# Turning round the first product of shared tiles, and reordering the loads ahead of the expert stage

## The diff under test

The first product of a pair tile is turned round: the transposed rows of one expert (64 columns) are the stationary side, 512 columns of its first matrix are streamed, and the two experts' products alternate between the two column halves of the array. The result has rows on partitions, so ScalarE and VectorE copy it out without bias, TensorE turns it back in eight transposes after the second product of the tile before, and the bias and ReLU follow on what was turned. The product waits for both first matrices before it starts; the slots of the ring are free after the plain copy. Ahead of the expert stage the queue of loads is reordered: of the early tiles' rows only two are loaded ahead of the second matrices instead of five, the third first matrix comes after the last second matrix, and the residual rows of the last four batches (`h_all` to `h_dram`) are stored during tiles 4 to 7.

```diff
...
 X_LEAD = 2
+KEEP_LATE, KEEP_AT = 12, 4
 W1_RING = 3
...
         second_rows = [place(f"second_rows{i}", [P, XW], at=a) for i in range(PAIRS)]
+        bias_act = place("bias_act", [P, 2, KF // 2], at=a)
+        plain_act = place("plain_act", [P, HIDDEN // 2], at=a)
         assert a[0] <= turn_at
...
         w2_short = [place(f"w2_short{i}", [P, W2_SIZE], at=a) for i in range(W2_SHORT)]
+        bias_dve = place("bias_dve", [P, 2, KF // 2], at=a)
+        plain_dve = place("plain_dve", [P, HIDDEN // 2], at=a)
         assert a[0] <= w2_at
...
             return 16 * sum(copies if pair(n) else 1 for n in range(i % X_RING, i + 1, X_RING))
+
+        def products(i):
+
+            return 2 * (i + 1) + 2 * sum(at <= i for at in PAIR_AT)
+
+        def evictions(i):
+
+            return i + 1 + sum(at <= i for at in PAIR_AT)
 
...
 
+            def keep_residual(b):
+                for rows in (slice(0, SPREAD), slice(SPREAD, LEN)):
+                    to = slice(b * LEN + rows.start, b * LEN + rows.stop)
+                    sp.dma_start(h_dram[to, :], h_all[rows, cols(b)]).then_inc(kept, 16)
+
             def keep_rows(b):
...
                     sp.dma_start(acc[to, :], hn_all[rows, hcols(b)]).then_inc(kept, 16)
-                    sp.dma_start(h_dram[to, :], h_all[rows, cols(b)]).then_inc(kept, 16)
+                if b < KEEP_LATE:
+                    keep_residual(b)
 
...
                 else:
-                    old, old_side = LOADS[j - W1_RING]
-                    if not pair(old) or old_side == 0:
-                        sp.wait_ge(h_ev_act, old + 1)
-                    if not pair(old) or old_side == 1:
-                        sp.wait_ge(h_ev_dve, old + 1)
+                    old, _ = LOADS[j - W1_RING]
+                    sp.wait_ge(h_ev_act, evictions(old) - (1 if pair(old) else 0))
+                    sp.wait_ge(h_ev_dve, evictions(old) - (1 if pair(old) else 0))
                 e = sp.value_load(slot_of(*LOADS[j]), min_val=0, max_val=EXPERTS - 1)
...
                     load_first_weights(0)
+                    load_first_weights(1)
                     sp.wait_ge(placed_early, 16 * TOP * EARLY_BATCHES)
-                    for i in range(X_FIRST):
-                        load_rows(i)
-                    load_first_weights(1)
-                    load_first_weights(2)
+                    load_rows(0)
+                    load_rows(1)
                 if n == BATCH - 1:
...
                     load_second_weights(0)
+                    load_rows(2)
+                if n == BATCH + 1:
+                    load_first_weights(2)
                 if due(n - 2):
...
 
+            load_rows(3)
+            load_rows(4)
             for i in range(W1_RING, TILES):
+                if i == KEEP_AT:
+                    sp.wait_ge(kept, 32 * (BATCH + KEEP_LATE))
+                if KEEP_AT <= i < KEEP_AT + BATCH - KEEP_LATE:
+                    keep_residual(KEEP_LATE + i - KEEP_AT)
                 if i == EARLY:
...
                 if i >= RING:
-                    pe.wait_ge(h_ev_act, i - RING + 1)
-                    pe.wait_ge(h_ev_dve, i - RING + 1)
+                    pe.wait_ge(h_ev_act, evictions(i - RING))
+                    pe.wait_ge(h_ev_dve, evictions(i - RING))
                 if pair(i):
...
                         pe.wait_ge(w1_in[j % W1_RING], 16 * (j // W1_RING + 1))
-                        for f in range(KF):
-                            for k in range(KD):
-                                at = k * HIDDEN + f * P
-                                mm = pe.matmul(hidden[i % RING][s][:, f * SHORT:(f + 1) * SHORT],
-                                               w1[j % W1_RING][:, at:at + P], xcol[i % RING][:, k, side(s)],
+                    for half in range(2):
+                        for k in range(KD):
+                            at = k * HIDDEN + half * HIDDEN // 2
+                            for s in range(2):
+                                mm = pe.matmul(hidden[i % RING][half][side(s), :], xcol[i % RING][:, k, side(s)],
+                                               w1[load_of(i, s) % W1_RING][:, at:at + HIDDEN // 2],
                                                start=(k == 0), stop=(k == KD - 1))
...
 
+            def turn_hidden(i):
+                for half, plain, evicted in ((0, plain_act, h_ev_act), (1, plain_dve, h_ev_dve)):
+                    pe.wait_ge(evicted, evictions(i) - 1)
+                    for f in range(KF // 2):
+                        mm = pe.transpose(hidden[i % RING][half][:, f * P:(f + 1) * P], plain[:, f * P:(f + 1) * P],
+                                          ident[:, :])
+                    mm.then_inc(h_mm, 1)
+
             def second_product(i):
...
                 dst = bank[4 - i % RING][:, 0:DIM]
-                pe.wait_ge(h_ev_act, i + 1)
-                pe.wait_ge(h_ev_dve, i + 1)
+                pe.wait_ge(h_ev_act, evictions(i))
+                pe.wait_ge(h_ev_dve, evictions(i))
                 if pair(i):
...
                 second_product(i - 1)
+                if i < TILES and pair(i):
+                    turn_hidden(i)
 
...
             for i in range(TILES):
-                act.wait_ge(h_mm, 2 * i + 1)
-                if i >= RING:
-                    act.wait_ge(y_mm2, i - RING + 1)
-                b1 = w1[load_of(i, 0) % W1_RING][:, KD * HIDDEN:W1_SIZE]
-                if not pair(i):
+                if pair(i):
+                    act.wait_ge(h_mm, products(i) - 3)
+                    for s in range(2):
+                        act.activation(bias_act[:, s, :],
+                                       w1[load_of(i, s) % W1_RING][:, KD * HIDDEN:KD * HIDDEN + KF // 2], ACT.Copy)
+                    act.activation(plain_act[:, :], hidden[i % RING][0][:, :], ACT.Copy).then_inc(h_ev_act, 1)
+                else:
+                    act.wait_ge(h_mm, products(i) - 1)
+                    if i >= RING:
+                        act.wait_ge(y_mm2, i - RING + 1)
+                    b1 = w1[load_of(i, 0) % W1_RING][:, KD * HIDDEN:W1_SIZE]
                     for f in range(KF // 2):
...
                                             ACT.Relu, bias=b1[:, f:f + 1])
-                else:
-                    for f in range(KF):
-                        op = act.activation(hcol[i % RING][:, f, side(0)],
-                                            hidden[i % RING][0][:, f * SHORT:(f + 1) * SHORT],
-                                            ACT.Relu, bias=b1[:, f:f + 1])
-                op.then_inc(h_ev_act, 1)
+                    op.then_inc(h_ev_act, 1)
                 if i + 1 < TILES:
...
                     scale_results(i - 1)
+                if pair(i):
+                    act.wait_ge(h_ev_act, evictions(i) - 1)
+                    act.wait_ge(h_mm, products(i) - 1)
+                    for f in range(KF // 2):
+                        for s in range(2):
+                            op = act.activation(hcol[i % RING][:, f, side(s)],
+                                                hidden[i % RING][0][:, f * P + s * SHORT:f * P + (s + 1) * SHORT],
+                                                ACT.Relu, bias=bias_act[:, s, f:f + 1])
+                    op.then_inc(h_ev_act, 1)
                 if i in (1, 2):
...
                 if i >= RING:
-                    dve.wait_ge(h_mm, 2 * (i - RING + 1))
+                    dve.wait_ge(h_mm, products(i - RING))
                 dve.tensor_copy(xcol[i % RING][:, :, :], bank[0][:, 0:DIM].rearrange(
...
 
+            def plain_hidden(i):
+                dve.wait_ge(h_mm, products(i) - 2)
+                for s in range(2):
+                    dve.tensor_copy(bias_dve[:, s, :],
+                                    w1[load_of(i, s) % W1_RING][:, KD * HIDDEN + KF // 2:W1_SIZE])
+                dve.tensor_copy(plain_dve[:, :], hidden[i % RING][1][:, :]).then_inc(h_ev_dve, 1)
+
             def columns_hidden(i):
-                dve.wait_ge(h_mm, 2 * i + 2)
+                dve.wait_ge(h_mm, products(i))
                 if i >= RING:
...
                 if pair(i):
-                    b1 = w1[load_of(i, 1) % W1_RING][:, KD * HIDDEN:W1_SIZE]
-                    for f in range(KF):
-                        op = dve.tensor_scalar(hcol[i % RING][:, f, side(1)],
-                                               hidden[i % RING][1][:, f * SHORT:(f + 1) * SHORT],
-                                               b1[:, f:f + 1], 0.0, ALU.add, ALU.max)
+                    dve.wait_ge(h_ev_dve, evictions(i) - 1)
+                    for f in range(KF // 2):
+                        for s in range(2):
+                            op = dve.tensor_scalar(hcol[i % RING][:, KF // 2 + f, side(s)],
+                                                   hidden[i % RING][1][:, f * P + s * SHORT:f * P + (s + 1) * SHORT],
+                                                   bias_dve[:, s, f:f + 1], 0.0, ALU.add, ALU.max)
```

(10 more changed lines are left out.)

## The program it belongs to

```python
def _L0_ffn_ref(tgt, Wr, br, W1, b1, W2, b2, gamma, beta):   # tgt (16, 113, 256), W1 (8, 1024, 256), W2 (8, 256, 1024)
    logits = jnp.einsum('bsd,ed->bse', tgt, Wr) + br
    top_v, top_i = jax.lax.top_k(logits, 2)
    top_w = jax.nn.softmax(top_v, axis=-1)
    router_w = jnp.sum(jax.nn.one_hot(top_i, n_exp) * top_w[..., None], axis=-2)
    h = jax.nn.relu(jnp.einsum('bsd,efd->bsef', tgt, W1) + b1)
    o = jnp.einsum('bsef,edf->bsed', h, W2) + b2
    tgt2 = jnp.einsum('bsed,bse->bsd', o, router_w)
    return _layer_norm(tgt + tgt2, gamma, beta)

h = _L0_tok_ref(x, L0_tok_W, L0_tok_b, L0_tok_pos_embd)
h = jnp.concatenate([h, txt], axis=1)
h = h + _L0_attn_ref(_layernorm(h), ...)          # Mamba-2: projections, scan over 113 steps, gate, W_out
h = h + _L0_ffn_ref(_layernorm(h), ...)
```

## Baseline

| | us |
|---|---|
| time, median of 3 runs (lowest, highest) | 469.08 (468.89, 469.14) |
| the profiled execution: its time, its span | 471.64, 469.5 |
| TensorE busy with matmuls, whole span | 413.8 (88%) |
| TensorE idle, 177.9 to 185.4, ahead of the second product of tile 0 | 7.5 |
| TensorE busy, 200 to 280 and 300 to 430 | 80.0 and 130.0 |
| granted clock, 180 to 200 and 280 to 300, share of full speed | 0.74 and 0.74 |
| granted clock, 200 to 280 and 300 to 430 | 1.00 |
| DMA share of the slices of 20 us, 200 to 420 | 0.55 to 0.99 |
| last indirect add lands | 443.0 |

### Its profile

One profiled execution on the slowest core, in us unless ns is written; L12 is line 12 of the kernel. 1 busy time (PEld: TensorE's weight loads), 2 busy tenths in 40 slices (PEclk: granted clock), 3 DMA queues, 4 the chain that ended last, 5 costly groups with the idle time before them and its releaser, 6 DMA issues.

```text
span 469.5 us, 9107 instructions
## 1 busy us (share of the span) xinstructions
PE 413.8 (88%) x2732; PEld 344.7 (73%) x2732; DVE 264.3 (56%) x964; ACT 171.9 (37%) x581; POOL 148.1 (32%) x119
## 2 busy tenths in 40 slices
PE   5999999999998883999999998999999999999000
PEld 4784566666665673899999998899989989988000
DVE  0696878888998882376624431342345545241096
ACT  1365977677776520031221211121312121211042
POOL 4140023345433652112221311134312423223274
PEclk9998999999999897899999995999999999999655
DMA  8903745744435999488789899848795698642344
GB/s 262 319 32 121 244 141 195 213 142 129 137 106 150 210 359 410 146 236 236 200 252 323 224 222 367 290 147 242 263 315 189 201 347 247 203 114 22 62 138 138
DMA packets 37362, 97.35 MB, mean 207 GB/s; under 512 B 5641, under 2 KB 23977, under 8 KB 30265
## 3 DMA queue, kind: packets, MB, share of 16 engines
q1 hardware_dynamic: 29092, 84.94, 55.6%
q0 software_dynamic: 6352, 10.29, 11.2%
q10 hardware_dynamic: 1872, 1.55, 1.1%
HBM read 81.39 MB, written 15.37 MB: 206 GB/s over the span
## 4 chain that ended last, share of the span: by engine, by line
PE 49%; DMA 31%; issue 7%; DVE 5%; SPq 4%; ACT 2%; POOL 1%; DVEq 0%; ACTq 0%; POOLq 0%
DMA acc<-yrow,xrow 20%; PE bank L831 10%; PE bank L805 9%; PE bank L646 6%; DMA w<-in_w 6%; PE bank L629 5%; PE bank L728 5%; DMA acc<-yrow,second_rows 4%; PE bank L717 2%; PE bank L573 2%; PE bank L794 2%; PE bank L609 1%; PE bank L621 1%; DVE stats L1694 1%; DVE h_end L1720 1%
## 5 line engine op out<-in xcount | busy, mean ns | idle before, releaser
L831 PE MATMUL bank<-w,hcol 128*128 x448 | 105.3, 390 | 7.5 <-issue 7.5
L805 PEld LDWEIGHTS bank<-xcol,w 128*128 128x128 f32 x896 | 103.9, 192 | 3.1 <-issue 2.0
L1813 POOL DMA_INDIRECT acc<-yrow,xrow x32 | 49.7, 1553 | 177.1 <-DMA acc<-yrow,xrow 88.5
L805 PE MATMUL bank<-xcol,w 128*128 128x128 f32 x896 | 105.2, 276 | 0.4 <-DVE rank L1343 0.4
L831 PEld LDWEIGHTS bank<-w,hcol 128*128 128x128 f32 x448 | 86.0, 197 | 18.9 <-issue 7.6
L1047 ACT ACTIVATE yrow<-bank,rate 128x256 f32<-128x256 f32 x32 | 15.2, 475 | 150.3 <-PE bank L831 127.8
L1438 DVE TENSOR_SCALAR hcol<-bank,w 128x128 f32<-128x128 f32 x112 | 31.5, 344 | 56.3 <-PE bank L805 56.2
L1445 DVE SCALAR_TENSOR_TENSOR yrow<-brow,rate,yrow 128x256 f32<-128x256 f32 x32 | 16.5, 514 | 58.6 <-ACT yrow L1047 58.6
L1061 ACT ACTIVATE hcol<-bank,w 128x128 f32<-128x128 f32 x112 | 32.0, 369 | 43.8 <-PE bank L805 37.5
L1788 POOL DMA_INDIRECT xg<-hn_all,numbers x32 | 36.8, 1149 | 25.9 <-ACT hn_all L1005 12.3
L728 PE MATMUL bank<-w_out,yt 128*113 128x256 f32 x128 | 33.0, 403 | 2.1 <-DVE yt L1254 2.0
(11 more groups left out here) (185 smaller groups left out, 535.5 us busy)
## 6 DMA issues: line engine op xcount, KB each, us to landing
w<-in_w SPq DMA_DIRECT2D x36, 1028.0 KB, 6.5
w<-in_w SPq DMA_DIRECT2D x8, 1024.0 KB, 8.2
w_short<-in_w SPq DMA_DIRECT2D x8, 1024.0 KB, 8.3
decs<-dec_dram SPq DMA_DIRECT2D x16, 452.0 KB, 4.3
xrow<-xg SPq DMA_DIRECT2D x28, 129.5 KB, 4.8
brow<-in_b SPq DMA_DIRECT2D x28, 128.0 KB, 4.7
h_end<-h_dram POOLq DMA_DIRECT2D x1, 1808.0 KB, 15.1
acc<-hn_all SPq DMA_DIRECT2D x16, 112.0 KB
```

Of the source, the lines that this page charges most:

```text
L805: mm = pe.matmul(dst, w1[j % W1_RING][:, at:at + P], xcol[i % RING][:, k, :], start=(k == 0), stop=(k == KD - 1))
L831: mm = pe.matmul(dst, hcol[i % RING][:, k, :], w2[:, bass.ds(e, 1), k * DIM:(k + 1) * DIM], start=(k == 0), stop=(k == KF - 1))
L1813: pool.indirect_dma_start(acc, bass.IndirectOffsetOnAxis(of[:, X_TOKEN:X_TOKEN + 1].bitcast(U32), 0), yrow[i % Y_RING][rows, :], None, com ...
```

## On the chip

New time over old: 0.9741, so faster.

| | before | after |
|---|---|---|
| time, median of 4 runs, us | 468.99 | 457.07 (455.16 to 457.95) |
| ratio to before, 95% interval | | 0.9741 (0.971 to 0.9772) |
| profiled execution: time, span, us | 471.64, 469.5 | 457.95, 455.8 |
| second product of tile 0 starts, us | 185.45 | 178.22 |
| TensorE ends its last product, us | 434.4 | 416.7 |

Each end is a start plus a duration of the rows: before, 427.37 + 7.07 for TensorE and 439.25 + 3.78 for the add; after, 409.59 + 7.07 and 425.88 + 3.71. TensorE gained 17.8 us, the last add 13.4. The profiled execution of before took 2.7 us more than the median and that of after 0.9 us more, so gains read between these two traces are about 1.8 us larger than those of the medians (11.9 us).

A forecast was written before the change was run, and what follows sets the result against it. It took the path to be bound by the last second matrix's load ahead of the expert stage, and by back-to-back indirect adds after about 337 us. Sum: 469 - 8 - 2.5 = 458.5 us, range 451 to 465.

The forecast's parts named there:

- Gain of the order: Ahead of the expert stage: new load order removes most of 7.5 + 3.1 us at tile 0's second product; 8 us counted.
- 2 to 3 us for the third first matrix: Ahead of the expert stage: the third first matrix, issued behind the last second matrix, may give back 2 to 3 us.
- A stall at tile 14: At tile 14, the second first matrix was already late and the product needs both, so that tile saves nothing.
- 2 MB fewer in front of the load: Before the last second matrix's load: about 2 MB taken away, 8 us, so it lands about when TensorE asks.
- The rate of 200 to 250 GB/s: Stretch ahead of the last second matrix: said to move 200 to 250 GB/s, making about 2 MB worth 8 us.
- Saving per pair: Pairs' first product: 8.1 us becomes 3.5 to 4 plus 0.9 to 1.8 for transposes; about 3.3 us saved, 13 in all.
- Tile 14 saves nothing: First pair tile: turned product needs both first matrices, the second was already late, so no saving there.
- Savings lost in the chain of adds: After about 337 us indirect adds run back to back; the later three tiles' savings mostly end there, 2 to 3 us counted.
- the last add lands 13 us after TensorE is done: End of the kernel before: the last indirect add was said to land 13 us after TensorE is done.
- 2.5 for the pairs: Pair tiles: part of their saving that reaches the end through the adds, counted as 2 to 3 us, 2.5 in the sum.

## Afterwards

### Why the prediction was right, and which of its sizes were not

The forecast was 458.5 us in 451 to 465, and the time came out at 457.07.

**Main cause: shown.** Most of the gain comes from the order of the loads ahead of the expert stage, not from the turned product of the pairs. With the new order alone the kernel took 460.62 us (ratio 0.9823); with the turned product alone 467.89 (0.9933); on that chip every execution of the first (458.75 to 463.53) was faster than every one of the second (464.28 to 471.64). The two ratios multiplied give 0.9757, and both together measured 0.9741. The order removes the idle time of TensorE ahead of tile 0's second product (7.5 us before, none after) and the reduced clock behind it: the next first product starts 10.1 us earlier.

**Gain of the order, counted at 8 us: mechanism right, size somewhat short.** I had taken off 2 to 3 us for the third first matrix, which is now loaded late; it gave nothing back, and the next first product started 10.1 us earlier, nearly the whole 7.5 us of idle time and 3.1 us of slow product that I had listed. At the end of the kernel the new order alone was worth 8.3 us by its ratio and 10.2 by the medians.

**A stall at tile 14, taken as a fixed loss: it was not.** Before, tile 14 (the first pair) waited 1.3 us and then took 7.09 us for half a product at half the clock; with the order alone there was no wait and full clock, and the product of tile 15 started 15.2 us earlier instead of 10.1. What decides this stall was not tested, but eight traces sort in one way. It stood in all four in which the 15 us read-back of the residuals was issued 11.6 to 12.2 us before TensorE was ready for tile 14: the kernel before, the turned product alone, and both kernels with twelve adds left out. It was missing in all four in which the read-back was issued 8.4 to 8.5 us ahead: the changed kernel, the order alone, and the two smaller changes of the order told of next. There tile 15 waited instead, 3.1 us in the changed kernel and 0.5 to 0.9 in the others. GpSimd issues the read-back behind the add of tile 10, and leaving twelve adds out of the changed kernel brought a stall of 4.8 us back. So the stall may go whenever the adds fall further behind TensorE, whatever brings that about; this is argued from the eight traces and not shown.

**The reason for the gain, "2 MB fewer in front of the load": only a part of it.** With the same bytes in front, but the three first matrices issued ahead of the rows, the idle time fell from 7.5 to 3.0 us and the kernel took 466.72 us (0.9941). The queue of SyncE spends 2.2 us on the rows of one tile and waits for nothing there. With five tiles in a row and one large load ahead of them, the DMA engines moved 220 GB/s from 150 to 160 us; with three large loads ahead they moved 338, and with two, as in the changed kernel, 297. Taking one matrix away from the front brought the idle time only to 5.8 us (467.4 us, 0.9952), where the old order showed 6.5 to 7.5. So issue time was the missing part of the mechanism. The rate of 200 to 250 GB/s by which I turned 2 MB into 8 us was a misreading as well: the kernel before moved 161 to 220 GB/s from 150 to 165 us and 370 to 412 from 165 to 185, and at the latter 2 MB are 5 us (an estimate from these rows). That the 8 us came out near was in part luck. In the changed kernel the last second matrix was issued at 164.23 us instead of 169.22, and no second matrix took more than 10.4 us to land instead of 15.03. So it was there by 174.6 us, at least 3.6 us before TensorE asked for it. The Trainium skill, DMA: Bandwidth & Descriptors, Anatomy of one DMA — SWDGE (gpsimd) path, says that a semaphore wait is served by the issuing sequencer before dispatch. No run here shows what such a wait costs in this queue, as there was none in this stretch.

**Saving per pair, forecast 3.3 us: too large.** The pair's first product took 7.09 us from its start to the next turn of rows (325.24 to 332.33), not 8.1, which was a mean that held tile 14's slow half. The turned one takes 3.59 (349.11 to 352.70) and its eight transposes 0.87 (356.43 to 357.30): 2.6 us saved, 10.5 in four pairs. TensorE kept 2.7 of them beside the new order: it was done at 416.7 us, against 419.3 with the order alone. The rest turned into waits and a slow product. This is the timeline of TensorE after:

```profile
276.68 0.60 PE L840 MATMUL bank<-ident,plain_dve 128*128 128x128 f32 x4
280.38 5.44 PE L831 MATMUL bank<-xcol,w 128*128 128x128 f32 x32 [3.10 <-DMA w<-in_w]
...
363.16 3.67 PE L859 MATMUL bank<-w_short,hcol 128*64 128x256 f32 x32 [1.91 <-ACT hcol L1115]
...
390.21 3.65 PE L820 MATMUL bank<-w,xcol 128*64 128x512 f32 x16 [0.91 <-DMA w<-in_w]
```

Tile 15 waits 3.1 us for its first matrix and then loses 1.6 us to a falling clock; tile 29 waits 0.9 us, as the turned form needs both first matrices at its start. The wait at tile 24 comes from the chain of adds. ScalarE scales tile 23's result into a slot that an add must free, and the pair's ReLUs stand behind that in its order:

```profile
360.42 0.47 ACT L1083 ACTIVATE yrow<-bank,rate 128x256 f32<-128x256 f32 x1 [5.75 <-DMA acc<-yrow,xrow]
360.80 1.74 ACT L1115 ACTIVATE hcol<-bank,bias_act 128x64 f32<-128x64 f32 x8
```

**"Tile 14 saves nothing": right only net.** Its turned product ran at full clock (268.93 to 272.51), but the wait moved to tile 15, and tile 16 started at 289.57 against 288.28 with the order alone.

**Savings lost in the chain of adds: right in kind, wrong in place and in one number.** I wrote that the last add lands 13 us after TensorE is done. It was 8.6 us before; 12.9 is the lag after. TensorE's last two second products run until 434.4, and I had read its end as 430. I had also let the order's gain pass to the end whole and only the pairs' be lost. But of TensorE's 15.1 us with the order alone the last add kept 10.7, and of 7.3 with the turned product alone it kept 2.7. With twelve of the 36 adds left out of both kernels the lag was 6.7 and 6.8 us, and the medians lay 16.2 us apart (451.92 and 468.08) where they lie 11.9 apart with all adds. In the changed kernel TensorE last stands in the chain that sets the end at 247 us, ahead of all four pairs; in the kernel before at 303.5 us. The end still came 2.7 us earlier in its trace than with the order alone; by which path is not shown, and the times do not settle it, as the ratio of the order alone is only known within 1% (0.9726 to 0.992).

**The sum.** Its two terms were 8 us for the order and 2.5 for the pairs. Tried alone, they were worth 8.3 and 3.1 us by the ratios (10.2 and 2.9 by the medians), 11.9 together. Both terms came out a little short. Behind that stand steps that were off by more: the start of the stage (10.1), the stall (5.1, not counted), the pairs on TensorE (10.5 saved, 2.7 kept), and the adds, which took 4.4 us from the order alone.

### What to carry to other kernels

Ahead of a load that an engine will wait for, count the issue time of the queue as well as the bytes: issue the large transfers first and the many small ones behind them, and look for stretches in which the DMA engines move half of what they can. When one operand of a product has 64 rows or fewer, making it the stationary side in column halves took 4.5 us instead of 7.1, transposes included, but the saving is only worth what the next chain lets through. Before speeding up an engine, read how far behind it the chain after it ends: here TensorE gained 17.8 us and the serial indirect adds passed on 13.4. And compare several traces before crediting a stall's end to a change: the stall at tile 14 also went with two other changes.

### What the runs showed that was not expected

The granted clock followed waits of nearly the same length differently. After the 1.3 us wait at tile 14 of the kernel before it was at the lower level (share 0.50, the 1.2 GHz of the engine's two levels) from 284 to 293 us. After the 1.9 us wait at tile 24 of the kernel after it stayed at 1.00, as it did after the 0.9 us wait at tile 15 with the order alone. The cost varies too: with twelve adds left out of the kernel before, the same wait of 1.3 us was followed by a half product of 5.54 us. These rows show it for the kernel before:

```profile
283.00:285.00 2.00, 1.05 (x5) 1.05 (x6) 0.00 (x0) 1.51 (x8) 0.00 (x0) 0.61 1.00 368
285.00:287.00 2.00, 2.00 (x12) 2.00 (x11) 0.00 (x0) 0.00 (x0) 1.54 (x1) 0.50 0.94 348
```

and these for the kernel after:

```profile
361.00:363.00 2.00, 0.26 (x3) 0.02 (x1) 2.00 (x10) 2.00 (x11) 1.95 (x2) 1.00 1.02 431
363.00:365.00 2.00, 1.84 (x18) 1.52 (x20) 1.90 (x9) 0.66 (x4) 1.16 (x1) 1.00 0.99 414
```

So a short wait can cost far more than its length: at tile 14 the half product took 7.09 us where the first half took 3.68. The Trainium skill, TensorE: Matmul & The Clock Gate, HAM oscillation — how this bites in real kernels, says that waits for DMA between groups of matmuls bring the clock down. The traces agree in part: the waits for DMA of 1.3 us (before, tile 14) and 3.1 us (after, tile 15) were followed by the lower level, the wait for DMA of 0.9 us was not, nor was the wait of 1.9 us for ScalarE.

The other surprise is how near the lag of the last add lay in three kernels: 12.9 us in the changed kernel, 13.0 with the order alone and 13.1 with the turned product alone, though TensorE ended at 416.7, 419.3 and 427.2 us. It is no constant: in the traces with the three first matrices issued ahead of the rows and with the third one issued last it was 10.3 and 10.6 us.
